# Query projection columns in another order, so that each query-stack transfer fills 16 rows of 8 heads

### What is the reference?

```python
c_q = _layernorm(x @ W_d_q.T + b_d_q, q_norm_g, q_norm_b)
q = (c_q @ W_u_q.T + b_u_q).reshape(B, T, H, dh).transpose(0, 2, 1, 3)
q_n, q_r = (q[..., :dqn], q[..., dqn:])
q_r = _rotary(q_r)
...
q_full = jnp.concatenate([q_n, q_r], axis=-1)
k_full = jnp.concatenate([k_n, k_r], axis=-1)
scores = jnp.einsum('bhqd,bhkd->bhqk', q_full, k_full) * scale
scores = jnp.where(causal[None, None], scores, -jnp.inf)
probs = jax.nn.softmax(scores, axis=-1)
...
x = _layernorm(x + attention)
x = _layernorm(x + feed_forward(x))
```

### Which lines change?

Each query-stack transfer writes 16 rows (all dimensions) of 8 heads, where it wrote 8 rows of all 16 heads. For that, partition p of half n of the query tile must hold dimension p // 8 of head 8n + p % 8, so the columns of the query projection weight are put in that order when it is split into its high and low part, once, at the start. The number of transfers, their bytes and their runs of 1 KB stay as they were, and so do the six key-stack transfers.

```diff
                     for row, part in ((0, q_h), (16, q_l), (32, q_h)):
                         for n in range(2):
-                            sp.dma_start(qs[row + n * DN:row + (n + 1) * DN, :, :].bitcast(F32),
+                            sp.dma_start(qs[row:row + DH, n * (H // 2):(n + 1) * (H // 2), :].bitcast(F32),
                                          part[:, n, :].bitcast(F32)).then_inc(stack_in, 16)
...
                 rw = raw_wq
+                by_half = rw[:, 0:2 * P].rearrange("p (d a j) -> p a d j", d=DH, a=2)
+                high, low = (w[:, :].rearrange("p (a d j) -> p a d j", a=2, d=DH) for w in (wq_h, wq_l))
...
-                dve.tensor_copy(wq_h[:, :], rw[:, 0:2 * P]).then_inc(prep_d, 1)
+                dve.tensor_copy(high, by_half).then_inc(prep_d, 1)
                 dve.wait_ge(prep_d, 6)
-                dve.tensor_tensor(wq_l[:, :], rw[:, 0:2 * P], wq_h[:, :], ALU.subtract).then_inc(up_ready, 1)
+                dve.tensor_tensor(low, by_half, high, ALU.subtract).then_inc(up_ready, 1)
```

### What does the profiler show before the change?

The page is one execution under the profiler, slowest core; times in us unless marked ns, Lnnn a source line. Parts: engine busy times, 40 slices in busy tenths (PEclk is TensorE's granted clock), DMA queues, the critical chain, the costliest instruction groups (busy, mean ns, idle before and its releaser), DMA issues.

```text
span 774.7 us, 13371 instructions
## 1 busy us (share of the span) xinstructions
PE 613.9 (79%) x4348; PEld 492.3 (64%) x4408; DVE 402.6 (52%) x982; ACT 310.1 (40%) x631; POOL 306.0 (39%) x493
## 2 busy tenths in 40 slices
PE   3249695997979988796969696969696979889772
PEld 2136464776757867685857585857575767767662
DVE  2333432563544666474747373747565665636432
ACT  3103131352533545362635353535354454535532
POOL 3511121241432536262525353443435363525533
PEclk9999999995875999898989898989999898989976
DMA  6314122041130415142322323141415040410000
GB/s 236 65 30 69 42 43 56 15 83 29 33 79 15 90 33 90 33 72 50 57 66 43 80 34 75 38 84 31 92 24 99 19 89 18 84 28 16 14 14 27
DMA packets 39539, 42.52 MB, mean 55 GB/s; under 512 B 2896, under 2 KB 36816, under 8 KB 39504
## 3 DMA queue, kind: packets, MB, share of 16 engines
q1 hardware_dynamic: 39504, 42.07, 26.5%
HBM read 12.44 MB, written 4.19 MB: 21 GB/s over the span
## 4 chain that ended last, share of the span: by engine, by line
PE 40%; SPq 22%; DMA 21%; issue 6%; DVE 5%; ACT 3%; POOL 3%; ACTq 0%; POOLq 0%; DVEq 0%
DMA k_stack<-kn_l 21%; SPq L357 12%; PE g_bank L264 11%; PE s_bank L454 8%; SPq L349 7%; PE t_bank L479 5%; PE y_bank L494 4%; PE f_bank L264 4%; SPq L362 2%; PE g_bank L385 2%; PE g_bank L463 2%; PE y_bank L497 2%; PE s_bank L451 2%; DVE latT_l L786 1%; SPq L327 1%
## 5 line engine op out<-in xcount | busy, mean ns | idle before, releaser
L1026 POOL TENSOR_SCALAR_AFFINE_SELECT probs<-probs 128x256 f32<-128x256 f32 (+1 forms) x192 | 93.4, 486 | 338.8 <-ACT probs L678 338.7
L678 ACT ACTIVATE probs<-t_bank 128x512 f32<-128x512 f32 x192 | 114.7, 597 | 250.4 <-PE t_bank L479 250.3
L794 DVE TENSOR_REDUCE mx<-s_bank 128x2 f32<-128x512 f32 (+1 forms) x192 | 131.4, 685 | 132.0 <-PE s_bank L454 131.2
L454 PE MATMUL s_bank<-k_stack,q_stack 48*128 48x128 f32 (+1 forms) x512 | 124.4, 350 | 82.4 <-DMA k_stack<-kn_l 73.3
L454 PEld LDWEIGHTS s_bank<-k_stack,q_stack 48*128 48x128 f32 x512 | 85.7, 223 | 42.6 <-issue 31.8
L479 PE MATMUL t_bank<-q_stack,k_stack 49*128 49x128 f32 (+1 forms) x512 | 104.1, 310 | 0.0
L1033 POOL TENSOR_TENSOR h_l<-gu,h_h 128x256 fp32r<-128x256 f32 x96 | 70.4, 733 | 55.7 <-ACT h_h L650 55.2
L479 PEld LDWEIGHTS t_bank<-q_stack,k_stack 49*128 49x128 f32 x512 | 87.2, 223 | 0.5 <-issue 0.2
L451 PEld LDWEIGHTS s_bank<-mask_s 128*128 128x128 bf16 x192 | 20.0, 104 | 104.4 <-DMA k_stack<-kn_l 68.5
L264 PE MATMUL f_bank<-wdn_h,h_h 128*128 128x256 f32 x192 | 63.1, 346 | 5.3 <-POOL h_l L1033 5.3
L697 ACT ACTIVATE th<-g_bank,half_gs 128x256 f32<-128x256 f32 x83 | 39.4, 474 | 61.5 <-PE g_bank L264 59.7
(11 more groups left out here) (146 smaller groups left out, 1252.2 us busy)
## 6 DMA issues: line engine op xcount, KB each, us to landing
q_stack<-q_h SPq DMA_DIRECT2D x64, 128.0 KB
xT_raw<-in_xT SPq DMA_DIRECT2D x16, 256.0 KB, 9.6
k_stack<-latT_h SPq DMA_DIRECT2D x32, 128.0 KB
q_stack<-q_l SPq DMA_DIRECT2D x32, 128.0 KB
k_stack<-kn_h SPq DMA_DIRECT2D x32, 128.0 KB
xb<-in_x SPq DMA_DIRECT2D x16, 256.0 KB, 2.6
out<-x SPq DMA_DIRECT2D x16, 256.0 KB, 6.6
k_stack<-latT_l SPq DMA_DIRECT2D x16, 128.0 KB
```

The source lines that it names most:

```text
L454: mm = pe.matmul(o[:, n * w:(n + 1) * w], qs[0:TERMS, h, q0:q0 + P], ks[0:TERMS, h, 0:w], start=False, stop=True, skip_group_check=True)
L678: nc.scalar.activation(flat(o), t_bank[i % 2][:, :], ACT.Exp, scale=DH ** -0.5).then_inc(p_exp[i], 1)
L794: dve.tensor_reduce(o, view, AX.X, ALU.max).then_inc(s_max[i], 1)
L1026: pool.affine_select(out=v, in_=v, compare_op=ALU.is_ge, fill=0.0, base=0, pattern=[[0, PER if small else 2], [1, P]], channel_multiplier= ...
```

### How long did it take before?

| | us |
|---|---|
| median of 3 runs | 768.3 |
| lowest, highest | 767.78, 770.01 |
| profiled execution, span | 774.7 |

### Did it help?

The edit cost 2.9% of the run time.

| | before | after |
|---|---|---|
| median, us | 769.15 | 792.97 |
| lowest to highest, us | 767.78 to 777.36 | 781.54 to 802.04 |
| runs | 4 | 4 |
| profiled execution, span, us | 774.7 | 779.8 |
| TensorE matmul busy, us | 613.9 | 630.3 |

The ratio of the times is 1.0292, with a 95% interval of 1.0182 to 1.0401: slower, where a gain of some 13% was forecast. The two profiled executions lie nearer together than the medians do: the one of the kernel after is the fastest of its four (781.54 us), and the span of the kernel before, 774.7 us, is longer than three of its four times.

The account below looks back on a forecast made before the run. TensorE was taken to wait once per batch for stack transfers using half the DMA engines. Shorter pauses (70 us) and a steadier clock (28 us) off 768.3 gave 670; predicted 672 us, between 648 and 708.

Parts of the forecast that it names:

- 15 times 4.7 us: TensorE's pauses between batches: about 15 pauses, each 4.7 us shorter as the last key transfer lands earlier, 70 us in all.
- 12 times 2.3 us: After the pauses: clock stays at 1.00 instead of some 5.5 us at half rate, returning 2.3 us some 12 times, 28 us.
- That the six query transfers would be cut over 16 engines instead of 8: Query-stack transfers: 16 rows each raise the common divisor of both outer sizes, hence the engine count, from 8 to 16.
- That twice the engines move twice as much, so that six transfers take 4.7 us instead of 9.5: Query-stack transfers: six take 9.5 us at 83 GB/s; over all engines, at twice the rate, they take half.
- That the last key transfer would land 4.7 us earlier: End of each batch's stack transfers: faster query transfers bring the last key landing, which ends TensorE's pause, about 4.7 us forward.
- That the issue stall of the first two query transfers would shrink: Issue of the first two query transfers: their 3.73 us, where two later ones need 1.26, should shrink with faster draining.
- the way to a slower kernel that the prediction named: Query transfer issue: 16 rows cost more to issue than draining saves, say 1 us per batch, 783 us; slower had chance 0.03.
- That the pause would shrink to 1.5 us and the clock then stay at 1.00: TensorE between batches: 6.17 us of idleness falls to some 1.5 us, leaving the clock at 1.00, returning about 2.3 us.

### Why was the prediction wrong?

The forecast was 672 us (648 to 708); the kernel took 792.97 us, where the kernel before took 769.15. The prediction's own terms, 15 times 4.7 us and 12 times 2.3 us off 768.3, add up to 670. Its steps, one by one:

**That the six query transfers would be cut over 16 engines instead of 8: right.** The DMA share in the query part (the times of all packets over 16 engines' time) went from 0.56 to 1.12, there are 768 more small packets, and the stacks' semaphore is updated 150 times a batch where it was 108. The Trainium skill (DMA: Bandwidth & Descriptors, on why a DMA increments its semaphore by 16) takes the number of engines from a common divisor of the outer sizes of both sides, 8 before and 16 after; the trace agrees.

**That twice the engines move twice as much, so that six transfers take 4.7 us instead of 9.5: wrong, and this is the step that failed.** It took a DMA share of a half to mean that eight busy engines were the limit. The rate in the query part rose only from 83 to 117 GB/s, and a 1 KB packet went from 107 to 154 ns. The cause is the rows written: all engines of a transfer write into neighbouring rows, before and after. With the stack rows interleaved, so that each transfer writes every third row, and nothing else changed, the kernel before ran its query part at 141 GB/s with the same eight engines at a share of 0.54, and took 727.25 us. With both, the interleaved rows and this change, the kernel took 658.65 us. In that layout the sixteen engines do pay, 2.32 us a batch (20.68 to 18.36 us from the first key issue to the last landing), which is half of the 4.7 us forecast, and the query part runs at 147 GB/s against 139; with neighbouring rows they cost 0.57 us (23.55 to 24.12). That is the main cause: the change doubled the engines at a place where the destination, not the engines, set the rate. That the destination sets it is shown for the query part; the key part, which lost the lead again, is open (below). The Trainium skill (SBUF — State Buffer, on the DMA port swizzle) has four neighbouring partitions, and the four that lie 32 above them, share one port. By that rule 8 neighbouring rows reach 2 ports and 16 reach 4, with four engines at each in both cases, while 16 rows at a step of three reach 8. The runs agree that spread rows go faster, and in the pairing: with the transfers to rows 0 and 32, and to 8 and 40, issued one behind the other, the kernel before fell from 83 to 68 GB/s and took 844.37 us. For one transfer at a time the rule would leave a packet at 107 ns, where the trace has 154. What the transfers in flight together write probably makes the difference: successive query transfers wrote rows 0 to 7 and then 8 to 15 before, and rows 0 to 15 twice after. With the order changed so that rows 0 to 15 and 16 to 31 take turns, the kernel after had packets of 128 ns and 135 GB/s.

**That the last key transfer would land 4.7 us earlier: wrong.** It lands 0.57 us later. While the query transfers run the kernel after is ahead (117 against 83 GB/s), but in the 8 us that follow it moves 97 and 99 GB/s where the kernel before moved 129 and 141. Why the key part suffers so stays open. Issuing the transfers so that successive ones write other rows gave back 0.47 us. The load of the next input behind the stack transfers does not explain it alone. The two last batches, which have none, take 21.3 and 21.7 us from first to last landing in the kernel after's first trace, against 21.7 and 21.8 before, so the lag is absent there. But it is also absent in the second to fifth batch, which have one (21.9 to 22.3 us against 21.9 to 22.6), and a third trace of the kernel after takes 22.2 and 22.4 us in the last two.

**That the issue stall of the first two query transfers would shrink: wrong.** They took 3.80 us, against 3.73. So the way to a slower kernel that the prediction named, transfers that cost more to issue, is not what happened either.

**That the pause would shrink to 1.5 us and the clock then stay at 1.00: the premise failed, the mechanism held.** The pause stayed at 6.11 us, against 6.17, and the clock was at half behind it as before. In the kernel with the interleaved rows the pause is 0.78 us, the clock stays at 1.00 through the steady part, and a slot takes 33.2 us instead of 40.9. That is 7.7 us less a slot, where the forecast had 4.7 and 2.3.

**Where the loss comes from.** The last stack transfer lands 0.57 us later instead of 4.7 us earlier, and this lengthens an ordinary slot from about 41.0 us to between 41.4 and 42.0. The larger part is the clock: after some pauses the half clock lasts 30.7 us instead of 6.8, and such a slot takes 49.5 us instead of 41.6. In the profiled executions the ten slots behind the landing of the sixth batch take 429.1 us in the kernel after, with two such slots, against 407.6 before, with none. The first five slots go the other way, 210.8 us against 227.5, as the kernel before has its only long stretches there (23.9 and 30.7 us); so the spans differ by just 5.1 us. Three traces of the kernel after show 3, 3 and 5 stretches of 27 us or more, with spans of 779.8, 780.8 and 801.3 us and first to last landing at 22.9 us in all.

That the longer slot brings the long stretches on is what the traces suggest. A stretch at full clock (34.1 us) and one at half (6.8 us) take 41.0 us together. In the kernel before a slot takes as long, and from 310 to 600 us the landing that ends the pause comes 0.8 to 1.1 us after the clock's fall every time. In the kernel after it comes later from slot to slot, 0.25, 1.15 and 1.72 us after the fall in three successive slots, and the third fall is the long one (us, then busy time by engine, granted clock, DMA share, GB/s):

```profile
430.50:437.30 6.80, 5.58 (x32) 3.68 (x32) 1.22 (x3) 0.97 (x2) 1.57 (x3) 0.50 0.07 21
471.50:502.10 30.60, 28.93 (x134) 22.26 (x134) 11.53 (x30) 8.86 (x18) 6.58 (x12) 0.50 0.08 20
```

The same holds from 160 us on in all six traces of kernels with neighbouring rows. Where the landing came between 0.29 us before the fall and 1.51 us after it, the half clock lasted 6.8 us, 54 times; where it came 1.52 to 2.27 us after, 30.7 us, 18 times. Six cases lie outside these two ranges, with 3.4, 10.2, 23.9 or 27.3 us. The length of the pause does not tell the two apart: in the kernel after, two pauses of 6.21 us were followed by 6.8 and by 30.7 us. With the kernel after's transfers merely issued in another order, the landing came 0.47 us sooner, the slot was back at 41.0 us and the steady part had no long stretch. This goes by what coincides in the traces: the moment of the landing was not varied by itself. And one execution of the kernel before on another chip took 807.57 us, without a trace that would say why, so the size of the loss, 1.029 on one chip, need not be the same on every one.

### What carries over to other kernels?

A DMA share of a half does not show that the busy engines are the limit: here the same share went with 68, 83 and 141 GB/s. Compute the time of one packet, and if it differs between transfers of the same packet size (63, 107 and 154 ns here), look at which partitions they write before adding engines. For copies from SBUF to SBUF, spread the rows of each transfer over the partitions first; rows of a matmul's contraction may lie in any order as long as both operands agree, so this can be free, and here it was worth 14% together with the wider transfers. A pause of the matmul engine that is followed by a lower clock costs more than its own length, and gives back more when it goes: with the interleaved rows and the wider transfers a slot became 7.7 us shorter when the pause fell from 6.17 to 0.78 us.

### What was unexpected of the hardware?

- A permutation of six issues, with all bytes, rows and engines unchanged (query transfers to rows 0, 32, 8, 40, 16 and 24 in this order), took the kernel before from a median of 780.3 us to 844.37 (ratio 1.095).
- After equal pauses of some 6 us the half clock lasted 6.8 us in some slots and 30.7 us in others. Which of the two it was went with how long after the clock's fall the last stack transfer landed: up to 1.51 us for the short ones, 1.52 to 2.27 us for the long ones, in 72 of 78 slots. In the steady part the traces with slots of 41.0 us (the kernel before, and the kernel after with its transfers reordered) show no long stretch, those with slots of 41.4 to 42.0 us two to four, and the one whose ordinary slots take 42.6 to 43.7 us seven.
- The first key transfers, which read 8 neighbouring rows of the latent tile sixteen times over, run at 58 GB/s with a share of 0.40 (2 to 6 us after the first issue) in the kernel before, in the kernel after and with the interleaved rows alike. There the rows written made no difference, so reading few neighbouring rows may be a limit of the same kind; that was not tried.
- Sixteen engines on rows a step of three apart still have packets of 104 ns, against 63 ns with eight, at nearly the same rate (147 and 139 GB/s). So they do not seem free of one another even there; whether on the reading or the writing side was not tried.
